# Layer 1's value product on the other pair of banks, its next rows normalised before two maxima; layer 3's row gathers in pairs, its weights loaded in pieces of at most 512 KB

## The chip, the cores and the metric

One core of a Trainium2 chip runs the whole kernel in one launch. The metric is the device time of one execution in microseconds; lower is better.

## The reference

Four layers, each `x = x + attention(norm(x)) + feed_forward(norm(x))`, on 8 sequences of 512 rows of 256 floats. Cut to what the change touches:

```python
# layer 1: attention with rotary positions (16 query heads on 4 key heads), and slots
q, k, v = x @ Wq, x @ Wk, x @ Wv
p = softmax(rope(q) @ rope(k).T / sqrt(D))
attention = (p @ v) @ Wo
alpha = top-8 softmax weights of every row on 64 slots
slot_input = einsum('bts,btd->bsd', alpha, x)
gi = slot_input / (alpha.sum(axis=1) + 1e-08)        # then a GRU cell on the slots
feed_forward = einsum('bts,bsd->btd', alpha, S_new @ wv.T + bv) @ wo.T + bo
# layer 2: a scan, and a mixture of 8 experts (2 of 8 for each row) with a shared one
h = silu(xf @ W1[e]) * (xf @ W2[e]); y = h @ W3[e], weighted and summed over the row's experts
# layer 3: attention in a window of 128, and an FFN whose weights are integers with scales
w = (q.astype(float32) - 128.0).reshape(K // g, g, N) * scales[:, None, :]
feed_forward = 0.5 * (silu(norm(x) @ w1 + fc1_bias) @ w2 + fc2_bias)
```

## The kernel before

Each layer goes through the 8 sequences one by one, and one round of its loop does the back of one sequence (values, exponentials, weighting, output) and the front of the next (normalise, project, first scores), so that the engines have work of both. PSUM tiles are taken in fixed rings: `sc` (three single banks), `st` (two pairs of banks), `pu` (one bank); a name's place in the ring's plan decides its tile, and a matmul waits until the tile's last reader is through. In layer 1 a round starts with the values, the turned slot weights `AT`, the slot sums `SI` and the first exponentials, and the next rows are transposed after them. Layer 2 ends with the experts' work, 36 rounds of two blocks of 128 rows, gathered by expert; in it, ScalarE issues the loads of layer 3's weights in 12 chunks, one ahead of every three rounds, and VectorE prepares them after each chunk. In layer 3 GpSimd gathers the experts' output rows of the next sequence, and VectorE adds them to `xl` in the next round.

Of the kernel before, what the change touches and what calls it, by code (L numbers as in the profile page):

```python
# [15 lines left out]
BATCH, SEQ, DIM = 8, 512, 256  # L16
TT = SEQ // P
KT = DIM // P
# [15 lines left out]
PRE0, MAIN0, POST0, PRE1, MAIN1, POST1, PRE2, MAIN2, LAST2, MPRE, MMAIN, COMB, PRE3, MAIN3, POST3 = range(15)  # L34
# [17 lines left out]
def plans(plan0, plan1, plan2, plan3):  # L52

    return [plan0(FRONT[s], BACK[s]) for s in (PRE0, MAIN0, POST0)] + [plan1(FRONT[s], BACK[s]) for s in (PRE1, MAIN1, POST1)] + plan2 \
        + [plan3(FRONT[s], BACK[s]) for s in (PRE3, MAIN3, POST3)]
# [107 lines left out]
def parts_of(front, back, *items):  # L163

    return [u for part, uses in items if (front if part == "front" else back) for u in uses]


def unused(name):
    return [(("-", name), None)]


def e_uses(g, first=0, last=TT):
    return [(("E", g, kt, hp), "act") for kt in range(first, last) for hp in range(2)]
# [25 lines left out]

def st_plan1(front, back):  # L200
    return parts_of(front, back, ("back", [("V", "dve")] + e_uses(0, 0, 2)), ("front", [("T", "act")]),
                    ("back", e_uses(0, 2)), ("front", [("QQ", "dve"), ("KK", "dve"), ("H", "act")]), ("back", e_uses(1) + e_uses(2) + e_uses(3) + [("OT", "act"), ("OUT", "dve")]))


def pu_plan1(front, back):
# [58 lines left out]
def build(nc, d, out):  # L264
    ctx = ExitStack()
    with ctx:
        def sb(name, shape, dt=F32, stack=ctx):
            return stack.enter_context(nc.sbuf_tensor(name, shape, dt))
# [4 lines left out]
        def sem(name):  # L273
            return ctx.enter_context(nc.semaphore(name))
# [17 lines left out]
        bias_bc = sb("bias_bc", [P, 2, DIM])  # L292
# [34 lines left out]
        sc = Ring(sem, "sc", banks + [bank_m], plans(sc_plan0, sc_plan1, NOTHING, sc_plan3))  # L327
# [69 lines left out]
        def stack_ready(l, it, g):  # L397

            return stack_loaded[g].at(l, it, 0 if g > (2 if LAYER[l] == 1 else 1) else stack_loaded[g].per[l])
# [5 lines left out]
        def fence(eng):  # L405

            eng.sem_inc(fences, 1)
# [813 lines left out]
        def bc(name, n, parts_n=P):  # L1221

            return d[name].rearrange("(a n) -> a n", a=1).to_broadcast([parts_n, n])
# [325 lines left out]
        def dve1(dve, l, it, step):  # L1549
            front, back = FRONT[l], BACK[l]  # L1550
# [107 lines left out]
            def maxima(g, first, last):  # L1658
                for i in range(first, last):
                    dve_max(dve, l, it, step, g, i)  # L1660
                if last == 16:
                    dve_split_max(dve, l, it, step, g, ("S", g, 15))

            if back:
                ln_stats(dve, l, it, step, 1)
                dve_values(dve, l, it, None, 4)
                slot_means()
                maxima(2, 8, 10)
                ln_normalise(dve, l, it, 1)
                maxima(2, 10, 16)  # L1670
            if back:
                maxima(3, 0, 2)
            if front:
# [60 lines left out]
        def sp1(sp, l, it):  # L1734
# [11 lines left out]
            def rows(side, size, at, n):  # L1746
# [12 lines left out]
        wq3 = sb("wq3", [P, KT, DIM], F32, l3)  # L1759
        wk3 = sb("wk3", [P, KT, DIM], F32, l3)  # L1760
        wv3 = sb("wv3", [P, KT, DIM], F32, l3)
        wo3 = sb("wo3", [P, KT, DIM], F32, l3)
        mask_q = sb("mask_q", [P, DIM], BF16, l3)
        mask_k = sb("mask_k", [P, 2, DIM], BF16, l3)
        gamma = sb("gamma", [P, KT], F32, l3)
        beta = sb("beta", [P, KT], F32, l3)
        fc1 = sb("fc1", [P, KT, 1024], F32, l3)
        fc2 = sb("fc2", [P, 8, DIM], F32, l3)
        fc1_b = sb("fc1_b", [P, 8], F32, l3)
# [7 lines left out]
        fc1_q = sb("fc1_q", [P, KT * 1024], I32, raw)  # L1777
        fc2_q = sb("fc2_q", [P, 8 * DIM], I32, raw)
# [2 lines left out]
        l3.close()  # L1781
        attn.close()

        loads3 = [(wq3, d["wq3"]), (wk3, d["wk3"]), (wv3, d["wv3"]), (mask_q, d["mask_q"]), (mask_k, d["mask_k"]),
                  (gamma, d["gamma"]), (beta, d["beta"]), (fc1_q, d["fc1_q"]), (fc1, bc("fc1_s", KT * 1024).rearrange("p (k n) -> p k n", k=KT)),
                  (fc1_b, d["fc1_b"]), (fc2_q, d["fc2_q"]), (fc2, bc("fc2_s", 8 * DIM).rearrange("p (k n) -> p k n", k=8)), (wo3, d["wo3"]),
                  (bias_bc[:, 0, :], bc("fc2_b", DIM))]
        loaded3 = sem("loaded3")
        N3 = 16 * len(loads3)
        CHUNKS = 12  # L1790
        dve_set3, pool_set3 = sem("dve_set3"), sem("pool_set3")
        moments3 = sig("moments3", [0, 0, 0, (TT, 0)], "vector")
# [3 lines left out]
        def act_setup3(act, c):  # L1796

            if c == 0:
                act.wait_ge(*done(st, LAST2, 0, "OUT"))
            for dst, src in loads3[2 * c:2 * c + 2]:  # L1800
                act.dma_start(dst[:], src).then_inc(loaded3, 16)

        def dve_setup3(dve, c):

            if c < GROUPS:
                nc.vector.memset(k_3[0:96, c, :, :], 0.0).then_inc(dve_set3, 1)
            elif c < 2 * GROUPS:
                nc.vector.memset(k_3[96:98, c - GROUPS, :, :], 1.0).then_inc(dve_set3, 1)
            elif c == 8:
                dve.wait_ge(loaded3, N3)  # L1810
                flat = fc1[:, :, :].rearrange("p k n -> p (k n)")
                nc.vector.scalar_tensor_tensor(flat, fc1_q[:], -128.0, flat, ALU.add, ALU.mult).then_inc(dve_set3, 1)
            elif c == 9:

                nc.vector.tensor_scalar(fc2[:], fc2[:], 0.5, None, ALU.mult).then_inc(dve_set3, 1)
            elif c == 10:
                dve.wait_ge(dve_set3, 10)
                flat = fc2[:, :, :].rearrange("p k n -> p (k n)")
                nc.vector.scalar_tensor_tensor(flat, fc2_q[:], -128.0, flat, ALU.add, ALU.mult).then_inc(dve_set3, 1)
            else:  # L1820
                nc.vector.memset(q_3[0:96, :, :, :], 0.0).then_inc(dve_set3, 1)

        def pool_setup3(pool):
            pool.wait_ge(loaded3, N3)
            nc.gpsimd.memset(vext[:, :, :, HD:32], 1.0).then_inc(pool_set3, 1)
            nc.gpsimd.tensor_scalar(bias_bc[:, 0, :], bias_bc[:, 0, :], 0.5, None, ALU.mult).then_inc(pool_set3, 1)

# [207 lines left out]
        def pool_gather_rows(pool, l, it):  # L2035

            row = 0 if l == COMB else 1 if l == PRE3 else it + 2
            step_of = nc.gpsimd.tensor_copy(ycur[:], yidx[:, bass.ds(row, 1), :].rearrange("p a n -> p (a n)"))
            step_of.then_inc(indices_ready.sem, 1)
            pool.wait_ge(*indices_ready.at(l, it, 1))  # L2040
            fence(pool)
            for t in range(TT):
                for n in (t, TT + t):
                    nc.gpsimd.indirect_dma_start(gathered[:, n, :], None, yg_dram[:, :],
                                                 bass.IndirectOffsetOnAxis(ap=ycur[:, n:n + 1], axis=0))\
                      .then_inc(rows_gathered[t].sem, 16)
# [91 lines left out]
        def pool3(pool, l, it, step):  # L2138
            step.begin(l, it)
            if BACK[l]:  # L2140
                pool.wait_ge(*xn_ready.at(l, it))
                fence(pool)
                pool.wait_ge(*y_stored.at(MAIN3, 0))
                fence(pool)
                pool.wait_ge(*st.free["dve"].at(l, it))
                nc.gpsimd.tensor_tensor(xres[:], xl[:], bias_bc[:, 0:1, :].to_broadcast([P, TT, DIM]), ALU.add)\
                  .then_inc(xl_kept.sem, 1)
                pool.wait_ge(*xl_kept.at(l, it, 1))
                fence(pool)
                nc.gpsimd.tensor_tensor(xres[:], xres[:], xn[:, :, 0:DIM], ALU.add).then_inc(xres_ready.sem, 1)  # L2150

            if FRONT[l] and BACK[l]:
                ln_rsqrt(pool, l, it, step, 1)
            if FRONT[l]:
                pool.wait_ge(*moments3.at(l, it, TT))
                fence(pool)
                step.mark(nc.gpsimd.tensor_scalar(veps3[:], mv3[:, :, 1], EPS, None, ALU.add))
                step.wait()
                nc.gpsimd.tensor_tensor(rstd3[:], veps3[:], mhalf[:], ALU.pow).then_inc(rstd3_ready.sem, 1)
            if FRONT[l]:  # L2160
                for i in (2, 3):
                    pool.wait_ge(*parts_stored[i].at(l, it, 16))
                    fence(pool)
                pool.wait_ge(*stack_ready(l, it, 2))
                fence(pool)
                pool_gather_rows(pool, l, it)
            step.end()

# [1016 lines left out]
```

## Time and profile before

| what | value |
|---|---|
| time, median of 3 runs | 3215.06 us (3211.99 to 3218.7) |
| the profiled execution's own time, and its span | 3221.8 us, 3220.1 us |
| PE busy | 2939.6 us (91%) |
| DVE busy | 1874.1 us (58%) |
| ACT busy | 1331.4 us (41%) |
| POOL busy | 312.9 us (10%) |
| PE's share of the chain that ended last | 78%; DVE 10%, issue 4%, DMA 4%, ACT 3% |
| mean granted TensorE clock | 0.953 |

PE is TensorE, DVE VectorE, ACT ScalarE, POOL GpSimd, SP the queue that issues most DMAs. Busy time is counted over the whole span; the chain is followed back from the last instruction to what released each step, so its shares say what the time was spent on.

### The profile page before, as it was taken

The page shows a single profiled execution, that of the slowest core. Times are in us where ns is not written, and L with a number is a line of the kernel's source. Part 1 is how long each engine was busy: PE and PEld are TensorE (multiplying, and loading weights), DVE is VectorE, ACT ScalarE, POOL GpSimd, SP SyncE. Part 2 cuts the span into 40 slices and gives each one's busy share as a digit, 9 for nine tenths or more (in the row PEclk, how much of TensorE's full clock was granted, in tenths as well). Part 3 has the DMA queues.
Part 4 walks back from the last instruction along what each step waited for, and adds up shares of the span by engine and source line. Part 5 has one row for each costly group of instructions (what it writes and reads, how often), then busy time and mean ns, then how long its engine had stood idle before and what let it go on. Part 6 is the DMA issues. An engine that isn't in the chain of part 4 may idle for free.

```text
span 3220.1 us, 50032 instructions
## 1 busy us (share of the span) xinstructions
PE 2939.6 (91%) x14054; PEld 1746.3 (54%) x14087; DVE 1874.1 (58%) x4526; ACT 1331.4 (41%) x1921; POOL 312.9 (10%) x349
## 2 busy tenths in 40 slices
PE   5999999999978888888889999999999599999998
PEld 2455545554544444444445555556666366666666
DVE  5656665656637777777746776772222455555552
ACT  1544453445334555555553433423233144444443
POOL 0000000000000000000001111221111311111110
PEclk7999999999987999999998999999999699999999
DMA  6433542454221222112331110112211444333340
GB/s 209 134 107 90 163 126 97 108 151 138 72 66 54 63 63 65 57 53 67 101 139 66 41 52 33 46 46 74 100 64 60 102 97 93 93 93 93 93 92 16
DMA packets 143882, 279.77 MB, mean 87 GB/s; under 512 B 22256, under 2 KB 79984, under 8 KB 133456
## 3 DMA queue, kind: packets, MB, share of 16 engines
q1 hardware_dynamic: 131344, 244.90, 26.3%
q0 software_dynamic: 10464, 28.59, 3.2%
q10 hardware_dynamic: 2016, 5.58, 0.5%
q8 instruction: 28, 0.46, 0.1%
q14 instruction: 30, 0.25, 0.0%
HBM read 179.31 MB, written 99.68 MB: 87 GB/s over the span
## 4 chain that ended last, share of the span: by engine, by line
PE 78%; DVE 10%; issue 4%; DMA 4%; ACT 3%; SPq 1%; DVEq 0%; POOL 0%; ACTq 0%; POOLq 0%
PE bank L487 8%; PE bank_u L549 7%; PE pair L589 5%; PE pair L533 5%; PE pair L690 4%; PE pair L1951 4%; DVE nmax L860 3%; PE bank_m L487 3%; PE pair L2776 3%; PE bank_m L2740 3%; PE pair L734 3%; PE bank L2740 3%; PE pair L2391 3%; PE bank L510 2%; PE pair L498 2%
## 5 line engine op out<-in xcount | busy, mean ns | idle before, releaser
L766 ACT ACTIVATE probs<-pair 128x1024 f32<-128x1024 f32 x512 | 501.2, 1021 | 207.4 <-PE pair L533 206.3
L860 DVE TENSOR_REDUCE nmax<-bank 128x1 f32<-128x512 f32 x664 | 442.2, 685 | 218.0 <-PE bank L510 152.1
L860 DVE TENSOR_REDUCE nmax<-bank_m 128x1 f32<-128x512 f32 x360 | 246.4, 685 | 111.8 <-PE bank_m L510 65.9
L549 PE MATMUL bank_u<-probs,vext 128*32 128x512 f32 x2048 | 293.9, 648 | 0.6 <-ACT uraw L753 0.5
L510 PE MATMUL bank<-k_a,q_a 96*128 96x512 f32 x336 | 173.2, 550 | 21.8 <-DMA k_a<-parts_dram 18.1
L533 PE MATMUL pair<-q_a,k_a 98*128 98x512 f32 x512 | 173.9, 447 | 17.4 <-ACT probs L766 12.1
L1358 PE MATMUL bank<-k,q 62*128 62x512 f32 x328 | 129.7, 504 | 44.3 <-DVE nmax L860 37.1
L2076 DVE CUSTOM_DVE_ANT_0 bank<-bank,mask_q 128x128 f32<-128x128 f32 (+1 forms) x320 | 118.3, 416 | 75.9 <-PE bank L1855 75.1
L533 PEld LDWEIGHTS pair<-q_a,k_a 98*128 98x128 f32 x512 | 91.2, 203 | 115.7 <-ACT probs L766 69.0
L1986 ACT ACTIVATE probs<-pair 128x896 f32<-128x896 f32 x128 | 115.2, 919 | 73.2 <-PE pair L1873 73.2
L1951 PE MATMUL pair<-fc,hid 128*128 128x256 f32 x512 | 131.3, 382 | 6.0 <-ACT probs L1986 6.0
L747 ACT ACTIVATE mrow<-bank 8x512 f32<-8x512 f32 x94 | 54.2, 577 | 192.8 <-PE bank L519 192.8
L690 PE MATMUL pair<-w2e,hid 128*128 128x256 f32 x512 | 131.3, 382 | 2.0 <-ACT probs L766 2.0
L533 PE MATMUL pair<-q,k 64*128 64x512 f32 x512 | 117.7, 457 | 9.4 <-DMA q<-m_dram 4.5
L2812 DVE TENSOR_TENSOR mid<-bank,gate 128x352 f32<-128x352 f32 x73 | 38.3, 524 | 150.0 <-PE bank L2740 150.0
L589 PE MATMUL pair<-xnT,w1e 128*128 128x512 f32 x256 | 120.4, 592 | 0.0
L1873 PE MATMUL pair<-q,k 98*128 98x256 f32 (+1 forms) x512 | 118.4, 348 | 1.7 <-ACT probs L1986 1.7
L1358 PE MATMUL bank_m<-k,q 62*128 62x512 f32 x184 | 93.7, 509 | 22.3 <-DVE nmax L860 22.3
L510 PEld LDWEIGHTS bank<-k_a,q_a 96*128 96x128 f32 x336 | 65.2, 196 | 89.7 <-DVE nmax L860 38.4
L487 PE MATMUL bank<-hT,fc 128*128 128x512 f32 x224 | 106.8, 605 | 4.9 <-ACT hid L1978 4.9
L690 PEld LDWEIGHTS pair<-w2e,hid 128*128 128x128 f32 x512 | 94.7, 190 | 29.4 <-ACT probs L766 9.3
L1358 PEld LDWEIGHTS bank<-k,q 62*128 62x128 f32 x328 | 50.9, 196 | 110.0 <-DVE nmax L860 93.4
(385 smaller groups left out, 5725.8 us busy)
## 6 DMA issues: line engine op xcount, KB each, us to landing
parts_dram<-parts SPq DMA_DIRECT2D x64, 512.0 KB, 2.9
q_a<-parts_dram SPq DMA_DIRECT2D x32, 512.0 KB, 5.2
k_a<-parts_dram SPq DMA_DIRECT2D x32, 512.0 KB, 7.3
xs<-xres SPq DMA_DIRECT2D x24, 512.0 KB, 3.0
xl<-xs SPq DMA_DIRECT2D x24, 512.0 KB, 3.9
q<-parts_dram SPq DMA_DIRECT2D x96, 128.0 KB, 2.6
x_in<-xg SPq DMA_DIRECT2D x74, 128.0 KB, 2.1
yg_dram<-y_out POOLq DMA_DIRECT2D x72, 128.0 KB, 2.0
```

The costliest lines, as they stand in the source:

```text
L487: ins = nc.tensor.matmul(ring.tile(l, name)[0:width, :], weight[:, k, m * P + offset:m * P + offset + width], rhs[:, k, :], start=(k == 0) ...
L510: nc.tensor.matmul(sc.tile(l, name)[:], q(g, h)[:, qt * P:(qt + 1) * P].bitcast(F32R), k(g, h).bitcast(F32R), start=True, stop=True).then_ ...
L533: ins = nc.tensor.matmul(st.tile(l, name)[:, hh * SEQ:(hh + 1) * SEQ], k[:, kt * P:(kt + 1) * P].bitcast(F32R), q.bitcast(F32R), start=Tru ...
L549: ins = nc.tensor.matmul(bank_u[32 * h:32 * h + 32, :], vext[:, kt, kv(g, h), :], probs[:, kt % 2, h * SEQ:(h + 1) * SEQ], start=(kt == 0) ...
L589: ins = nc.tensor.matmul(st.tile(l, name)[:, half * SEQ:(half + 1) * SEQ], weight[:, k_, m * P:(m + 1) * P], xnT[:, k_, :], start=(k_ == 0 ...
L690: nc.tensor.matmul(st.tile(l, "OUT")[:, t * DIM:(t + 1) * DIM], hid0[:, i, t * P:(t + 1) * P], w2e[:, i, :], start=(i == 0 and t % 2 == 0) ...
L766: nc.scalar.activation(probs[:, kt % 2, hp * 2 * SEQ:hp * 2 * SEQ + n], st.tile(l, name)[:, 0:n], ACT.Exp).then_inc(st.free["act"].sem, 1)
L860: nc.vector.tensor_reduce(nmax[:, g % 2, qt, h:h + 1], sc.tile(l, name)[:], AX, ALU.max, negate=True).then_inc(sc.free["dve"].sem, 1)
L1358: ins = nc.tensor.matmul(sc.tile(l, ("S", g, i + j))[:], q(g, h)[:, qt * P:(qt + 1) * P].bitcast(F32R), k(g, h).bitcast(F32R), start=True, ...
L1873: ins = nc.tensor.matmul(tile[:, kt * DIM:kt * DIM + w], k_3[0:98, g, h, kt * P:(kt + 1) * P].bitcast(F32R), q_3[0:98, g, h, kt * P:kt * P ...
L1951: nc.tensor.matmul(st.tile(l, "OUT")[:, t * DIM:(t + 1) * DIM], hid3[:, i, t * P:(t + 1) * P], fc2[:, i, :], start=(i == 0 and t % 2 == 0) ...
L2740: ins = nc.tensor.matmul(s2.tile(l, name)[:, 0:352], x_inT[:, n, k * P:(k + 1) * P], moe_ab[:, bass.ds(e, 1), k, 352 * j:352 * j + 352].re ...
```

## The change

`st_plan1` gets one unused place ahead of `OT` and `OUT`, which moves these two, and the tile that the next round's values find, by one. `ln_normalise` goes from between `maxima(2, 8, 10)` and `maxima(2, 10, 16)` to before both. Layer 3's weights are loaded in other chunks and in halves, with four semaphores for one. `pool_gather_rows` waits for a score tile of the same round ahead of each pair of gathers, and no longer for stack 2.

```diff
--- before.py
+++ after.py
@@ -199,7 +199,8 @@
 
 def st_plan1(front, back):
     return parts_of(front, back, ("back", [("V", "dve")] + e_uses(0, 0, 2)), ("front", [("T", "act")]),
-                    ("back", e_uses(0, 2)), ("front", [("QQ", "dve"), ("KK", "dve"), ("H", "act")]), ("back", e_uses(1) + e_uses(2) + e_uses(3) + [("OT", "act"), ("OUT", "dve")]))
+                    ("back", e_uses(0, 2)), ("front", [("QQ", "dve"), ("KK", "dve"), ("H", "act")]), ("back", e_uses(1) + e_uses(2) + e_uses(3) + unused(0)
+                     + [("OT", "act"), ("OUT", "dve")]))
 
 
 def pu_plan1(front, back):
@@ -1665,9 +1666,8 @@
                 ln_stats(dve, l, it, step, 1)
                 dve_values(dve, l, it, None, 4)
                 slot_means()
-                maxima(2, 8, 10)
                 ln_normalise(dve, l, it, 1)
-                maxima(2, 10, 16)
+                maxima(2, 8, 16)
             if back:
                 maxima(3, 0, 2)
             if front:
@@ -1781,12 +1781,20 @@
         l3.close()
         attn.close()
 
-        loads3 = [(wq3, d["wq3"]), (wk3, d["wk3"]), (wv3, d["wv3"]), (mask_q, d["mask_q"]), (mask_k, d["mask_k"]),
-                  (gamma, d["gamma"]), (beta, d["beta"]), (fc1_q, d["fc1_q"]), (fc1, bc("fc1_s", KT * 1024).rearrange("p (k n) -> p k n", k=KT)),
-                  (fc1_b, d["fc1_b"]), (fc2_q, d["fc2_q"]), (fc2, bc("fc2_s", 8 * DIM).rearrange("p (k n) -> p k n", k=8)), (wo3, d["wo3"]),
-                  (bias_bc[:, 0, :], bc("fc2_b", DIM))]
+        def half(dst, src, i):
+            n = dst.shape[-1] // 2
+            return dst[:, i * n:i * n + n], src[:, i * n:i * n + n]
+
+        fc1_scale, fc2_scale = bc("fc1_s", KT * 1024), bc("fc2_s", 8 * DIM)
+        fc1_flat, fc2_flat = fc1[:, :, :].rearrange("p k n -> p (k n)"), fc2[:, :, :].rearrange("p k n -> p (k n)")
+        loads3 = [[(wq3[:], d["wq3"]), (gamma[:], d["gamma"])], [(wk3[:], d["wk3"]), (beta[:], d["beta"])],
+                  [half(fc1_q[:], d["fc1_q"], 0), (mask_q[:], d["mask_q"])], [half(fc1_q[:], d["fc1_q"], 1), (fc1_b[:], d["fc1_b"])],
+                  [half(fc1_flat, fc1_scale, 0), (mask_k[:], d["mask_k"])], [half(fc1_flat, fc1_scale, 1), (wv3[:], d["wv3"])],
+                  [half(fc2_flat, fc2_scale, 0)], [half(fc2_flat, fc2_scale, 1)],
+                  [half(fc2_q[:], d["fc2_q"], 0)], [half(fc2_q[:], d["fc2_q"], 1)], [(wo3[:], d["wo3"]), (bias_bc[:, 0, :], bc("fc2_b", DIM))], []]
         loaded3 = sem("loaded3")
-        N3 = 16 * len(loads3)
+        loaded3_by = [loaded3] * 6 + [sem("loaded3_scale2")] * 2 + [sem("loaded3_fc2")] * 2 + [sem("loaded3_last")] * 2
+        N3 = 16 * sum(len(loads) for loads in loads3[:6])
         CHUNKS = 12
         dve_set3, pool_set3 = sem("dve_set3"), sem("pool_set3")
         moments3 = sig("moments3", [0, 0, 0, (TT, 0)], "vector")
@@ -1797,8 +1805,8 @@
 
             if c == 0:
                 act.wait_ge(*done(st, LAST2, 0, "OUT"))
-            for dst, src in loads3[2 * c:2 * c + 2]:
-                act.dma_start(dst[:], src).then_inc(loaded3, 16)
+            for dst, src in loads3[c]:
+                act.dma_start(dst, src).then_inc(loaded3_by[c], 16)
 
         def dve_setup3(dve, c):
 
@@ -1811,9 +1819,10 @@
                 flat = fc1[:, :, :].rearrange("p k n -> p (k n)")
                 nc.vector.scalar_tensor_tensor(flat, fc1_q[:], -128.0, flat, ALU.add, ALU.mult).then_inc(dve_set3, 1)
             elif c == 9:
-
+                dve.wait_ge(loaded3_by[6], 32)
                 nc.vector.tensor_scalar(fc2[:], fc2[:], 0.5, None, ALU.mult).then_inc(dve_set3, 1)
             elif c == 10:
+                dve.wait_ge(loaded3_by[8], 32)
                 dve.wait_ge(dve_set3, 10)
                 flat = fc2[:, :, :].rearrange("p k n -> p (k n)")
                 nc.vector.scalar_tensor_tensor(flat, fc2_q[:], -128.0, flat, ALU.add, ALU.mult).then_inc(dve_set3, 1)
@@ -1822,6 +1831,7 @@
 
         def pool_setup3(pool):
             pool.wait_ge(loaded3, N3)
+            pool.wait_ge(loaded3_by[10], 32)
             nc.gpsimd.memset(vext[:, :, :, HD:32], 1.0).then_inc(pool_set3, 1)
             nc.gpsimd.tensor_scalar(bias_bc[:, 0, :], bias_bc[:, 0, :], 0.5, None, ALU.mult).then_inc(pool_set3, 1)
 
@@ -2040,6 +2050,9 @@
             pool.wait_ge(*indices_ready.at(l, it, 1))
             fence(pool)
             for t in range(TT):
+                if l != COMB:
+                    pool.wait_ge(*sc.filled(l, it, ("S", t // 2, 3 + 4 * (t % 2))))
+                    fence(pool)
                 for n in (t, TT + t):
                     nc.gpsimd.indirect_dma_start(gathered[:, n, :], None, yg_dram[:, :],
                                                  bass.IndirectOffsetOnAxis(ap=ycur[:, n:n + 1], axis=0))\
@@ -2161,8 +2174,6 @@
                 for i in (2, 3):
                     pool.wait_ge(*parts_stored[i].at(l, it, 16))
                     fence(pool)
-                pool.wait_ge(*stack_ready(l, it, 2))
-                fence(pool)
                 pool_gather_rows(pool, l, it)
             step.end()
```

## Rows read from the trace of the kernel before

**Rows 1.** Timeline, turn of layer 1: start, us, engine, line, operation, [idle before <-releaser]
```profile
1244.93 2.00 PE L498 MATMUL pair<-wv,xnT 128*128 128x64 f32 x16 [1.43 <-DVE xres L887]
...
1251.49 0.69 DVE L860 TENSOR_REDUCE nmax<-bank_m 128x1 f32<-128x512 f32 x1 [0.32 <-DVE gi L1623]
...
1252.69 3.05 DVE L466 TENSOR_SCALAR xn<-xl,mv,rstd 128x256 f32<-128x256 f32 x4
...
1255.87 1.97 PE L477 MATMUL pair<-ident,xn 128*128 128x128 f32 x8 [2.31 <-DVE xn L466]
```

**Rows 2.** Chain that ended last, the same turn: start, us, what
```profile
1254.70 1.06 DVE xn L466 x3
```

**Rows 3.** Chain that ended last, expert blocks (shorter pieces not listed)
```profile
2314.47 1.19 PE bank_m L2740 x4
2317.99 8.01 DMA x_in<-xg
2326.47 2.62 PE pair L2776 x6
2329.73 1.49 PE bank_m L2740 x4
```

## The prediction

> TensorE bounds the kernel (busy 91% of the span), so only its waits can be won. Three places are touched.
>
> Layer 1, at each of the seven turns from one sequence to the next: the value product waits 1.43 us for the output addition, because both use the same pair of PSUM banks [rows 1]. On the other pair it can start when TensorE is free. The next rows are normalised after two score maxima of 0.69 and 0.68 us, the four pieces stretch to 3.05 us beside a GpSimd addition, though three of them take 1.06 us, and their transposition has waited 2.31 us [rows 1, 2]. With values and slot weights 1.4 us earlier, the normalisation starts near 1249.9, and uncontended takes about 1.4 us. The two maxima, which two more scores ahead of the transposition need, then end near 1252.7, where they end now, so the transposition starts near 1253.8 instead of 1255.87: 2.1 us a turn. All that follows (exponentials, projections, stacks) hangs on it, so I keep nearly all: seven turns, about 14 us.
>
> Expert blocks: a block's rows wait behind weight loads. With 2 MB in one chunk they needed 8.01 us, and 15.3 us passed where two blocks of 4.45 us stand: 6.4 us lost [rows 3]. The same reading in the chain gives 3.6, 1.8 and 0.6 us for the chunks of 1 MB, 1 MB and 384 KB, 12 us in all. Nine chunks of 0.4 to 0.8 MB should lose about 1 us each, 9 in all: 3 us gained.
>
> Layer 3's gathers: the additions of gathered rows run back to back, 4 us or more after their data; the chain has no DMA wait there. Nothing.
>
> Sum: 3215 - 14 - 3 = 3198; part may come back in later DMA or DVE waits, so I say 3200 us, range 3189 to 3212.
>
> The strongest way to the other side: every chunk of about 512 KB costs a block as much as one of 1 MB does (3.6 us), 32 us against 12, and the turns of layer 1 give their 14 back: 3221 us.
>
> Chances: faster 0.76, within 0.2% 0.20, slower 0.04.

## The result, and the profile after

| | before | after |
|---|---|---|
| median of 22 runs each | 3219.19 us | 3227.02 us |
| lowest and highest | 3211.99, 3225.06 us | 3220.74, 3236.24 us |
| span of the profiled execution | 3220.1 us | 3221.4 us |
| its own time | 3221.8 us | 3223.4 us |

The ratio after to before is 1.0026, 95% interval 1.0018 to 1.0034: the change makes the kernel some 8 us slower. The median of the kernel before was 3215.06 us by three runs when the forecast was made and is 3219.19 us by 22. The two profiled executions lie closer together than the medians do, so the stages are read from the traces and the sizes are checked by timed runs.

A turn is the passage of layer 1 from one sequence to the next: from the start of the output product (L735), which ends one round, over the value product of the next round (L499) to the transposition of the next rows (L478). Here is a turn of the changed kernel, the one that answers to [rows 1]. This is the timeline: start, us, engine, line, operation, idle time before and what ended it.

```profile
1251.01 3.72 PE L735 MATMUL pair<-wo,oc 128*128 128x256 f32 x16 [0.68 <-ACT oc L758]
...
1254.88 1.23 DVE L888 TENSOR_TENSOR xres<-pair,xres 128x1024 f32<-128x1024 f32 x1 [1.76 <-PE pair L735]
...
1256.16 2.00 PE L499 MATMUL pair<-wv,xnT 128*128 128x64 f32 x16 [1.43 <-DVE xres L888]
...
1262.72 3.40 DVE L467 TENSOR_SCALAR xn<-xl,mv,rstd 128x256 f32<-128x256 f32 x4 [0.32 <-DVE gi L1624]
...
1263.51 2.46 POOL L990 TENSOR_TENSOR xres<-xres,bias_bc 128x1024 f32<-128x1024 f32 x1 [4.02 <-DMA xres<-xs]
...
1266.05 0.68 DVE L861 TENSOR_REDUCE nmax<-bank_m 128x1 f32<-128x512 f32 x1
1266.65 0.67 DVE L861 TENSOR_REDUCE nmax<-bank 128x1 f32<-128x512 f32 x1
1267.38 0.79 PE L1359 MATMUL bank_m<-k,q 62*128 62x512 f32 x1 [3.74 <-DVE nmax L861]
...
1268.53 1.97 PE L478 MATMUL pair<-ident,xn 128*128 128x128 f32 x8
```

Two things are seen. The value product (L499) still waits 1.43 us for the output addition (L888), to the hundredth what it waited in [rows 1]. And the normalisation (L467), now first, runs into GpSimd's addition (L990); the two maxima come behind both, and TensorE waits 3.74 us for them before two more scores (L1359) and the transposition (L478). From the output product's start to the transposition 17.6 us pass (1268.60 in the chain that ended last less 1251.01). The same stretch took 16.1 us before (1255.87 in [rows 1], less the output product's start, 1239.78 in the chain). The six turns that start with an output product cost 10.3 us more in all, the first turn 1.0 us more (14.82 instead of 13.84 us from the value product to the transposition). One of the six is of another kind: from 1427.11 it took 18.5 us, TensorE's granted clock averaged 0.72 in it, and GpSimd's addition was over when the normalisation began, which took 1.38 us. The other five took 17.6 to 17.7 us.

The expert blocks went the other way. The chain that ended last of the changed kernel has these loads of a block's rows in their first half (start, us from issue to landing, what), against up to 8.01 us in [rows 3]:

```profile
2243.24 3.83 DMA x_in<-xg
...
2270.75 3.72 DMA x_in<-xg
...
2298.13 3.81 DMA x_in<-xg
...
2325.61 4.66 DMA x_in<-xg
```

The view of the tile `x_in` says how long TensorE sat idle before its operations on it, until the rows had landed, and how often; first of the kernel before, then of the changed one:

```profile
L2728 PEld LDWEIGHTS bank<-ident,x_in x146: 138/141/144, 2177.2 to 2510.7; 128*128 128x128 f32 x146
...
  DMA x_in<-xg: 18.0, 8
```

```profile
L2739 PEld LDWEIGHTS bank<-ident,x_in x146: 138/141/145, 2188.4 to 2514.8; 128*128 128x128 f32 x146
...
  DMA x_in<-xg: 8.6, 13
```

TensorE's idle time for the rows fell from 18.0 us in 8 waits to 8.6 us in 13. From the first to the last of these 146 operations the kernel before takes 333.5 us, the changed one 326.4 us: 7.1 us gained, by more waits that are much shorter.

### The profile page after: what moved, and what is told of

It reads as the page before. It is cut to its first block, busy times and chain, and to the rows that moved or that the text cites. A ratio compares the mean times of both kernels' runs of the same rounds, so it can differ in the third digit from the quotient of the medians.

```text
span 3221.4 us, 50090 instructions
## 1 busy us (share of the span) xinstructions
PE 2939.6 (91%) x14054; PEld 1746.0 (54%) x14087; DVE 1873.8 (58%) x4526; ACT 1332.4 (41%) x1921; POOL 312.9 (10%) x349
## 4 chain that ended last, share of the span: by engine, by line
PE 77%; DVE 10%; DMA 4%; issue 4%; ACT 3%; SPq 1%; POOL 0%; DVEq 0%; ACTq 0%; POOLq 0%
PE bank L488 8%; PE bank_u L550 6%; PE pair L590 5%; PE pair L534 5%; PE pair L691 4%; PE pair L1961 4%; DVE nmax L861 3%; PE bank_m L488 3%; PE pair L2787 3%; PE bank_m L2751 3%; PE pair L735 3%; PE bank L2751 3%; PE bank L511 2%; PE pair L2402 2%; PE pair L499 2%
## 5 line engine op out<-in xcount | busy, mean ns | idle before, releaser
L534 PE MATMUL pair<-q_a,k_a 98*128 98x512 f32 x512 | 173.5, 446 | 17.7 <-ACT probs L767 12.3
L1359 PE MATMUL bank<-k,q 62*128 62x512 f32 x328 | 131.9, 511 | 44.2 <-DVE nmax L861 37.0
L1359 PE MATMUL bank_m<-k,q 62*128 62x512 f32 x184 | 96.0, 522 | 41.8 <-DVE nmax L861 41.8
L1359 PEld LDWEIGHTS bank<-k,q 62*128 62x128 f32 x328 | 51.9, 199 | 110.1 <-DVE nmax L861 93.6
```

Of the source, the lines that this page charges most:

```text
L534: ins = nc.tensor.matmul(st.tile(l, name)[:, hh * SEQ:(hh + 1) * SEQ], k[:, kt * P:(kt + 1) * P].bitcast(F32R), q.bitcast(F32R), start=Tru ...
L1359: ins = nc.tensor.matmul(sc.tile(l, ("S", g, i + j))[:], q(g, h)[:, qt * P:(qt + 1) * P].bitcast(F32R), k(g, h).bitcast(F32R), start=True, ...
```

## The experiments

### The moved normalisation alone

The kernel before, with this edit:

```diff
-                maxima(2, 8, 10)
                 ln_normalise(dve, l, it, 1)
-                maxima(2, 10, 16)
+                maxima(2, 8, 16)
```

> The kernel before with one thing moved: in layer 1 the next rows are normalised ahead of both score maxima. Theory M (the moved normalisation is the cost): from the output product's start to the transposition a turn takes 17.6 us as in the changed kernel, not 16.1, so six turns cost 9 to 10 us and the first about 1; time 8 to 14 us over the kernel before, about 3230. Theory R (the loss comes with the new place in the ring of pairs, the gathers or TensorE's clock): no difference of the time beyond 3 us, turns of 16.1 us.

It took 3231.15 us against 3220.96 us of the kernel before on the same chip, ratio 1.0037 (1.0024 to 1.0050). Its timeline has the same collision and the same wait as the changed kernel's:

```profile
1155.59 3.72 PE L734 MATMUL pair<-wo,oc 128*128 128x256 f32 x16 [0.68 <-ACT oc L757]
...
1167.29 3.48 DVE L466 TENSOR_SCALAR xn<-xl,mv,rstd 128x256 f32<-128x256 f32 x4 [0.32 <-DVE gi L1623]
...
1167.96 2.34 POOL L989 TENSOR_TENSOR xres<-xres,bias_bc 128x1024 f32<-128x1024 f32 x1 [3.90 <-DMA xres<-xs]
...
1172.03 0.79 PE L1358 MATMUL bank_m<-k,q 62*128 62x512 f32 x1 [3.82 <-DVE nmax L860]
```

As in the changed kernel, five of its turns took 17.6 to 17.7 us and one, at a clock of 0.72, took 18.4. So this move alone costs 10 us, which is more than the whole change loses.

### Everything but the moved normalisation

The changed kernel, with the edit above undone.

> The changed kernel with the normalisation put back behind the first two maxima; the place in the ring, the gathers in pairs and the loads in pieces are kept. Theory M: turns of 16.1 us again, the 7 us that the expert blocks gained and 1 to 2 us of layer 3's first round stay, so 6 to 10 us under the kernel before, about 3211. Theory R: as slow as the changed kernel, 3222 to 3230.

It took 3215.14 us against the same 3220.96 us, ratio 0.9987 (0.9977 to 0.9997). Its turns took 16.0 to 16.2 us again (in one, output product at 1152.85, transposition at 1168.83). The 5.8 us gained are just under the 6 to 10 us that were expected. Theory R falls: without the moved normalisation the kernel is not slow, whatever the place in the ring and the gathers do.

### The loads in pieces alone

The kernel before, with the new list of loads, its semaphores and their waits.

> The kernel before with the weights of layer 3 loaded in pieces of at most 512 KB in the new chunks and nothing else. The two traces say that the expert blocks take 331.5 instead of 338.6 us from their first input product to the last store: 5 to 9 us under the kernel before, about 3212. If that gain in the trace was a matter of where the loads happened to fall, within 3 us of the kernel before.

It took 3214.74 us, ratio 0.9985 (0.9974 to 0.9995), and its expert blocks 326.2 us by the same two marks. That is as fast as the run before within the noise: the new place in the ring and the gathers in pairs, which that one had besides, together bring or cost nothing that shows beside the 3 us of either interval. They were not run apart.

### The value product really freed

The changed kernel, with one more unused place in the plan of the round ahead of the loop, which only has a front:

```diff
 def st_plan1(front, back):
-    return parts_of(front, back, ("back", [("V", "dve")] + e_uses(0, 0, 2)), ("front", [("T", "act")]),
+    return parts_of(front, back, ("front", [] if back else unused(1)), ("back", [("V", "dve")] + e_uses(0, 0, 2)), ("front", [("T", "act")]),
```

> The changed kernel with one more unused place, at the head of the plan of layer 1's first round, so that the last reader of the first pair there is ScalarE. Then the value product waits for no release by VectorE, which in the changed kernel it still does by the counted wait that the first round imposes on the whole loop. Theory M with the counted wait: the value product starts within 0.5 us of the output product's end (1.43 us before), the normalisation runs ahead of GpSimd's addition in about 1.5 us instead of 3.4, and a turn takes 14.2 us, not 17.6; with six turns and the end round, 14 to 20 us under the changed kernel's layer 1 and 8 to 20 us under the kernel before in all, about 3203. Rival (the pair is not what the value product waits for): it still starts 1.4 us after, and the time is that of the changed kernel, 3220 to 3230.

It took 3192.57 us against 3220.96 us, ratio 0.9916 (0.9903 to 0.9930). The timeline of one turn:

```profile
1155.71 3.72 PE L735 MATMUL pair<-wo,oc 128*128 128x256 f32 x16 [0.69 <-ACT oc L758]
...
1159.27 1.89 PE L499 MATMUL pair<-wv,xnT 128*128 128x64 f32 x16
1159.58 1.23 DVE L888 TENSOR_TENSOR xres<-pair,xres 128x1024 f32<-128x1024 f32 x1 [1.77 <-PE pair L735]
...
1165.72 1.38 DVE L467 TENSOR_SCALAR xn<-xl,mv,rstd 128x256 f32<-128x256 f32 x4 [0.32 <-DVE gi L1624]
...
1168.09 2.36 POOL L990 TENSOR_TENSOR xres<-xres,bias_bc 128x1024 f32<-128x1024 f32 x1 [3.91 <-DMA xres<-xs]
...
1169.50 1.97 PE L478 MATMUL pair<-ident,xn 128*128 128x128 f32 x8
```

The value product now follows the output product with no idle time, 3.56 us after its start, and runs beside the addition, and the four pieces of the normalisation take 1.38 us, done 1 us before GpSimd starts. The turn takes 13.9 us (1169.57 in the chain that ended last less 1155.71). The rival, that the pair is not what the value product waits for, falls. The time fell by 28 us, more than the 8 to 20 us that were expected; the turns do not account for it all.

### GpSimd's addition held back

The changed kernel, with GpSimd waiting for the normalised rows ahead of its addition to the residual:

```diff
                 ln_rsqrt(pool, l, it, step, 1)
+                pool.wait_ge(*xn_ready.at(l, it, TT))
+                fence(pool)
                 pool_residual(pool, l, it, step)
```

> The changed kernel with GpSimd's addition of the bias to the residual rows held back, in layer 1, until the next rows are normalised; nothing else. It tells what of the 1.5 us a turn is the stretched normalisation and what is the order. Theory C (beside the GpSimd addition the normalisation stands still): the four pieces take 1.4 us instead of 3.4, the two maxima behind them end 2.0 us earlier, a turn takes 15.6 us from the output product to the transposition instead of 17.6 (16.1 in the kernel before), and the time is 10 to 16 us under the changed kernel, about 3213. Rival (the order alone, two maxima waiting behind the normalisation, costs it): turns stay near 17.6 us and the time near 3227.

The timeline of one turn:

```profile
1175.95 1.38 DVE L467 TENSOR_SCALAR xn<-xl,mv,rstd 128x256 f32<-128x256 f32 x4 [0.32 <-DVE gi L1624]
...
1177.58 2.36 POOL L990 TENSOR_TENSOR xres<-xres,bias_bc 128x1024 f32<-128x1024 f32 x1 [4.86 <-DVE xn L467]
...
1178.59 0.49 PE L1359 MATMUL bank_m<-k,q 62*128 62x512 f32 x1 [1.72 <-DVE nmax L861]
```

The normalisation takes 1.38 us, TensorE waits 1.72 us for the maxima instead of 3.74, and by the chain the turn takes 15.1 us (1164.25 to 1179.32): 2.5 us less than in the changed kernel. Five of the six turns are like it; the first took 19.1 us, at a granted clock of 0.66. The time was 3214.80 us against 3219.43 us of the kernel before on that chip, ratio 0.9976 (0.9961 to 0.9990). Against the changed kernel that is 12 us less by the medians and 16 us by the two ratios, 0.9976 and 1.0026. Theory C holds, and the turn was half a microsecond better than it said.

### The value product freed, the normalisation behind the maxima

The kernel of the freed value product, with the first edit undone.

> The kernel whose value product really waits for no release by VectorE, with the normalisation put back behind the first two maxima. If the moved normalisation is a cost only while it runs into GpSimd's addition, then with the value product freed the order matters little: the normalisation behind the maxima starts about 11.3 us after the output product's start, GpSimd's addition at 12.4 us, so its last piece may still be stretched; a turn takes 13 to 15 us beside 13.9 us with the moved one, and the time is within 8 us of 3193. If the move costs 1.5 us a turn whatever happens around it: turns of 12.4 us and 8 to 12 us less, about 3183.

It took 3190.11 us against 3219.43 us, ratio 0.9906 (0.9886 to 0.9926). The timeline of one turn:

```profile
1169.07 1.37 DVE L467 TENSOR_SCALAR xn<-xl,mv,rstd 128x256 f32<-128x256 f32 x4
1169.21 0.50 PE L1359 MATMUL bank_m<-k,q 62*128 62x512 f32 x1 [0.42 <-DVE nmax L861]
...
1170.30 2.37 POOL L990 TENSOR_TENSOR xres<-xres,bias_bc 128x1024 f32<-128x1024 f32 x1 [3.96 <-DMA xres<-xs]
...
1170.58 0.65 PE L478 MATMUL pair<-ident,xn 128*128 128x128 f32 x4 [0.62 <-DVE xn L467]
```

Here TensorE computes its two scores (L1359 at 1169.21) while VectorE normalises, and the turn takes 12.7 us (1157.86 to 1170.58), about 1.1 us less than with the normalisation first. The turn came out near the 12.4 us of the second theory, the time within the 8 us of the first. Over six turns 1.1 us are 7 us, but the two kernels' ratios, 0.9906 and 0.9916, can't be told apart. In the two traces the six stretches from the transposition to the next output product took 415.2 us here and 408.8 us with the normalisation first, which gives most of the 7 us back. The order alone costs about 1.1 us a turn; that this is worth time in the end was not shown.

The turns of all kernels, from the start of the output product, without the one turn at a low clock that three of them have (18.5, 18.4 and 19.1 us). The run with the loads alone, ratio 0.9985, has layer 1 as it was before.

| kernel | output product to value product | to transposition | measured ratio to before |
|---|---|---|---|
| before | 5.15 us | 16.1 us | 1 |
| changed | 5.15 us | 17.6 us | 1.0026 |
| normalisation moved alone | 5.15 us | 17.6 us | 1.0037 |
| changed, normalisation put back | 5.15 us | 16.1 us | 0.9987 |
| changed, GpSimd held back | 5.15 us | 15.1 us | 0.9976 |
| changed, value product freed | 3.56 us | 13.9 us | 0.9916 |
| value product freed, normalisation put back | 3.56 us | 12.7 us | 0.9906 |

## Why the prediction was wrong

The forecast was 3200 us, between 3189 and 3212, with a chance of 0.04 for slower. The kernel became 0.26% slower, 3227 against 3219 us. The main cause is the moved normalisation: put alone into the kernel before, it cost 10.2 us (3231.15 against 3220.96 us), and with it taken out of the changed kernel the rest of the change gained 5.8 us (3215.14 against 3220.96 us). A turn of layer 1 is its passage from one sequence to the next, counted from the start of the output product to the transposition of the next rows. In the traces the change makes the six turns that begin with an output product take 17.6 us (one 18.5) instead of 16.1, 10.3 us in all, and the first turn 1.0 us more. That is where the forecast had put its largest term, a gain of 14 us (2.1 us a turn).

**The step that failed: that on the other pair of banks the value product can start when TensorE is free.** It was read from the ring's plan alone. The unused place does put the output on the other pair, yet the value product waits for the addition exactly as before, 1.43 us. The reason, read from the kernel, is in how its function `vacated` counts the releases that a matmul waits for. The loop over the sequences has one wait for all its rounds, so the wait at the head of a round has to cover what came before the loop as well as what came before each later round. In the round ahead of the loop the pair was last read by VectorE (the keys), so every round of the loop waits for all of VectorE's releases up to its start, and the output addition is one of them, whichever pair it reads. The evidence: with one more unused place in the plan of the round ahead of the loop, so that ScalarE is the pair's last reader there, the value product followed the output product with no idle time, 3.56 us after its start instead of 5.15, and the kernel took 3192.57 us against 3220.96 us. In the changed kernel the wait vanished only in the last round, which stands behind the loop and so has only the loop's rounds to cover: the view of the tile `xres`, under "who waited for it (us, times)", counts 7 value products before (L498) and 6 after (L499).

```profile
  PE pair L498: 10.0, 7
```

```profile
  PE pair L499: 8.6, 6
```

**What hung on that step.** The forecast let the normalisation of the next rows start 1.4 us earlier and take 1.4 us uncontended, and took the two score maxima, now behind it, to end where they ended before. Since the value product did not start earlier, the normalisation ran straight into GpSimd's addition of the bias to the residual rows (2.46 us). Its four pieces, which take 1.38 us alone, took 3.40 us, and now two maxima stood behind them, for which TensorE waited 3.74 us before it could compute two more scores and transpose. In the old order the same stretching was there (3.05 us), but the maxima were done and TensorE computed those scores beside it. The Trainium skill, in GPSIMD Engine Reference, Specifications, says that GpSimd shares its SBUF interfaces with VectorE and contends with VectorE instructions in a two-port mode or with two SBUF inputs. The traces agree that the two contend (whether this normalisation runs in such a mode they do not show), and they show which one lost the time here: the longest of the pieces took 2.52 us in the changed kernel and at most 0.42 us where GpSimd came later, while GpSimd's own addition took 2.34 to 2.46 us with the normalisation beside it and 2.35 to 2.36 us without.

**The two parts of that cost, apart.** With GpSimd's addition held back until the rows are normalised, the turn took 15.1 us instead of 17.6, so the stretching is worth 2.5 us of a turn in this order. The order by itself costs about 1.1 us: with the value product freed and no collision, a turn took 13.9 us with the normalisation first and 12.7 us with it behind the maxima. The forecast had put no price on the order. The kernel before pays the stretching too, in its own order, which is why the change costs a turn only 1.5 us and not both prices.

**The size, had the step held.** The forecast had 2.1 us a turn and a transposition 14.0 us after the output product's start. With the value product freed it came at 13.9 us, 2.2 us earlier than before. The sum for a turn was right; its premise was not. There are six such turns and not seven: the last round transposes no next rows, and the first turn has no output addition to wait for and only lost 1.0 us by the new order.

**The expert blocks: right direction, the size off.** Forecast 3 us gained, by losses of 12 us before and 9 us after. Measured: 333.5 us between the first and last turned block before, 326.4 us after, and with the new loads alone 326.2 us; that kernel took 3214.74 us against 3220.96 us. TensorE's idle time for a block's rows fell from 18.0 us in 8 waits to 8.6 us in 13. So the cost of the new chunks, nine at about 1 us each, was sized rightly; the mis-sized term is the loss before, put at 12 us from the four long pieces of the chain that ended last, where TensorE sat idle for 18.0 us.

**Layer 3's gathers: right.** The forecast put them at nothing. The kernel with them, the new place in the ring and the new loads, 3215.14 us, and the one with the new loads alone, 3214.74 us, are equal within the noise of some 3 us either way.

**The warning that was given, and missed.** The forecast sought the way to a slower kernel in the loads (3221 us). It lay in layer 1, in a collision that the forecast had itself read in the rows before (3.05 us for pieces of which three take 1.06) and had counted as gone.

**What stays open.** The kernel whose value product was freed gained 28 us, more than 13 us of turns and 6 us of loads. In its trace the rest lies mostly between the transposition and the next output product, where work and order are the same. There the granted clock decides, as the view by windows shows (stretch, its length, busy time of PE, PEld, DVE, ACT and POOL, then the granted clock, DMA share and GB/s), first for the changed kernel, then for the one with the value product freed:

```profile
1090.83:1162.91 72.08, 64.81 (x361) 28.29 (x361) 53.78 (x111) 42.30 (x58) 0.00 (x0) 0.92 0.20 60
...
1358.26:1427.11 68.85, 61.57 (x360) 26.47 (x361) 53.76 (x111) 42.23 (x58) 0.00 (x0) 0.97 0.20 62
1445.59:1512.78 67.19, 59.92 (x361) 25.71 (x361) 53.95 (x111) 42.20 (x58) 0.00 (x0) 1.00 0.21 64
```

```profile
1087.43:1155.71 68.28, 61.02 (x361) 26.46 (x360) 53.76 (x111) 42.25 (x58) 1.10 (x1) 0.98 0.21 63
...
1497.51:1565.56 68.05, 60.78 (x362) 26.46 (x361) 53.79 (x111) 42.25 (x58) 0.86 (x1) 0.99 0.21 63
```

Six such stretches took 420.0 us in the kernel before and 408.8 us in the freed one, whose value product and turns do not lie in them. The higher clock is not the chance of one execution: its mean over the whole span was 0.956 to 0.961 in six executions of the freed kernel (mean 0.959), and 0.952 to 0.957 in 23 of the kernel before (mean 0.954). What raises it stays open. Shorter turns alone do not: with GpSimd's addition held back the turns of 15.1 us were followed by stretches of 70.3 us at 0.95, and with the value product freed and the normalisation behind the maxima, turns of 12.7 us were followed by stretches of 67.2 us at 1.00 and of 70.0 to 70.4 us at 0.95, 415.2 us in all.

## What to carry to other kernels

In a kernel that counts its waits as this one does, a wait inside a loop covers the round before the loop too: after a change of buffers look in the trace, or in the count, for what the round ahead of the loop imposes on all the others, before a gain is put on it. And an operation that is moved to the front of a chain takes its contention along: ask what it will now run beside, and who now stands behind it, since a stretched operation is cheap only as long as the busiest engine has work that does not wait for it. Large loads that run beside a loop with small loads of its own were better handed out in even pieces, one for each stretch of the loop: that alone was worth 6 us here, 3214.74 against 3220.96 us.

## What the runs showed of the hardware

- Four VectorE operations of 128x256 floats (tensor and two column operands, SBUF to SBUF) took 1.38 us alone and 3.40 us beside a GpSimd addition of 128x1024 floats. The piece that met the running addition, 0.42 us at most without it, took up to 2.52 us: it stood still for nearly all of the addition. The addition took 2.35 to 2.36 us where it met none of them in the kernel with the value product freed, and 2.34 to 2.46 us in the changed one where it did. VectorE's maxima over 128x512 floats in PSUM were not stretched: two of them took 0.68 us each within one addition of 2.37 us, in the kernel with the value product freed and the normalisation behind two maxima.
- The same stretch of layer 1 took 67.2 us at a granted clock of 1.00, 68.1 at 0.98, 70.3 at 0.95 and 72.1 at 0.92. Two of these stretches of one execution differ by 4.9 us, where the whole change is worth 8 us.
- A load of 128 KB that lands 2.1 us after its issue in the median took 8.01 us where 2 MB had been issued ahead of it from another queue, and 3.7 to 4.7 us where 512 to 768 KB had been.
